# A PSUM bank of its own for preparing work cut in pieces, plain scores 24 units ahead, and the shift in one transfer

### What does this kernel compute?

```python
# x: [16, 512, 128] float32, 16 heads of 8 columns
xn = layernorm(x)
def attention(x):                       # applied to xn
    xn2 = (x - mean) * rsqrt(var + EPS) * ln_g + ln_b
    q, k, v = (xn2 @ W + b for each)    # [B, T, H, 8]
    attn = einsum("bnhd,bmhd->bnmh", q, k) / sqrt(8)
    w = softmax(attn, axis=2)
    return einsum("bnmh,bmhd->bnhd", w, v)
out = x + attention(xn) + ffn(xn)       # ffn: 2 shared experts, top 2 of 8 routed ones
```

### What was edited?

- A bank ps_x is set aside. The output's transpose and the preparing work of later batches go there, cut in two or three pieces, one piece in each of successive steps and ahead of the values of the step. The ring ps_s has 3 slots instead of 4; ps_t keeps 3 and has only scores in the loop.
- ScalarE copies the transposed output from ps_x to o_raw in SBUF; VectorE inverts its sums; the multiplies by them are GpSimd's instead of VectorE's.
- The plain scores run 24 units ahead instead of 32: their 16 units of a group go from step 4 of one group to step 3 of the next. The transpose of the maxima stands at the end of step 4 instead of step 0, and the group that needs its shift starts three steps later instead of seven.
- The shift is moved by one transfer of all four rows instead of one transfer for each.

The bookkeeping of counts and the functions that only renumber units are left out of the diff.

```diff
-    SLOTS_S = 4
+    SLOTS_S = 3
     HALF = T // 2
     PV_LAG = 3
+    LATE = 8
...
+        o_raw = sb("o_raw", [P, T], F32)
...
+        ps_x = ctx.enter_context(nc.psum_tensor("ps_x", [P, T], F32))
...
-        EXTRA = {(0, 6): "vt", (1, 4): "xa", (2, 4): "q", (3, 0): "k", (3, 4): "v"}
+        ASIDE = (("out", 0, 4, 2), ("vt", 0, 7, 2), ("xa", 1, 3, 2), ("q", 2, 1, 3), ("out", 2, 5, 2),
+                 ("k", 3, 0, 3), ("v", 3, 4, 3))
...
+        def aside_piece(b, g, s):
+            for use in aside_uses(b):
+                kind, g0, s0, pieces = use
+                i = (g - g0) * STEPS + s - s0
+                if 0 <= i < pieces:
+                    return kind, i, pieces
+            return None, 0, 0
...
+        def plain_beside(b, g, k):
+            if k >= LATE:
+                return b, g, k - LATE
+            return (b, g - 1, k + LATE) if g else (b - 1, GROUPS - 1, k + LATE)
...
-            def load_shift(g, par, freed):
-                sp.wait_ge(s_freed, freed)
-                for j in range(GROUP):
-                    row = j * ROWS + SHIFT_SLOT
-                    sp.dma_start(q_stack[row:row + 1, g, :].bitcast(F32),
-                                 shift[j * NB:(j + 1) * NB, par, :].bitcast(F32)).then_inc(shift_loaded, 16)
+            def load_shift(g, par, use):
+                sp.wait_ge(s_freed, use + 1)
+                sp.dma_start(q_stack[SHIFT_SLOT:P:ROWS, g, :].bitcast(F32),
+                             shift[:, par, :].bitcast(F32)).then_inc(shift_loaded, 16)
...
+            def finish_output(n, g, par):
+
+                pool.wait_ge(recip_ready, n * 2 + (g // 2 + 1))
+                if not (fixed(n) and n < 2):
+
+                    pool.wait_ge(total_step, (n - 1) * TOTAL)
+                o = o_raw[:, :].rearrange("p (n j r) -> p n j r", n=NB, r=ROWS)
+                for i in range(2):
+                    dst = attn[:, par, :, (g + i) * GROUP * DH:(g + i + 1) * GROUP * DH].rearrange(
+                        "p n (j d) -> p n j d", d=DH)
+                    rb = recip[:, :, :, i:i + 1].broadcast_to([P, NB, GROUP, DH])
+                    pool.tensor_tensor(dst, o[:, :, :, i * PAIR_ROWS:i * PAIR_ROWS + DH], rb,
+                                       ALU.mult).then_inc(attn_done, 1)
...
                 if not at_start(b):
                     gather(b - 1)
+                    finish_output(b - 1, 2, 1 - par)
                     add_up(b - 1, 1 - par)
                 if prepares(b):
                     split_xa(b + 2)
                     split_q(b + 2, par)
+                finish_output(b, 0, par)
+                if prepares(b):
                     split_k(b + 2, par)
...
+            def prepare(kind, n, bank, i, pieces):
+                if kind in ("xa", "vt"):
+                    src = xa if kind == "xa" else vT[:, :].rearrange("p (n q) -> p n q", q=P)
+                    for t in range(i * NB // pieces, (i + 1) * NB // pieces):
+                        mm = pe.transpose(bank[:, t * P:(t + 1) * P], src[:, t, :], ident[:, :])
+                else:
+                    w = "qkv".index(kind)
+                    terms = ((wp_hi, xaT_hi), (wp_hi, xaT_lo), (wp_lo, xaT_hi))
+                    for k in range(i * 3 // pieces, (i + 1) * 3 // pieces):
+                        weight, rows = terms[k]
+                        mm = pe.matmul(bank, weight[:, w, :], rows[:, :], start=(k == 0), stop=(k == 2))
+                return mm
...
+            def prep_aside(kind, n, i, pieces):
+                if i == 0:
+                    wait_inputs(kind, n)
+                    x_free(x_use(kind, n))
+                mm = prepare(kind, n, ps_x[:, :], i, pieces)
+                if i == pieces - 1:
+                    mm.then_inc(x_filled, 1)
+
+            def turn_output(use, pairs, i, pieces):
+                if i == 0:
+                    pe.wait_ge(oT_ready, pairs)
+                    x_free(use)
+                for t in range(i * NB // pieces, (i + 1) * NB // pieces):
+                    mm = pe.transpose(ps_x[:, t * P:(t + 1) * P], oT[:, t * P:(t + 1) * P], ident[:, :])
+                if i == pieces - 1:
+                    mm.then_inc(x_filled, 1)
...
             for G in range(2):
                 pe.wait_ge(stacks_loaded[G], 32)
-                for k in range(UNITS):
+                for k in range(UNITS if G == 0 else UNITS - LATE):
...
                     for s in range(STEPS):
                         scores_turned(b, g, 2 * s)
                         scores_turned(b, g, 2 * s + 1)
-                        if ahead(b, g):
-                            for k in (2 * s, 2 * s + 1):
-                                scores(*s_use(b, par, "unit", g, k), g2, k)
+                        if 2 * s == LATE and ahead(b, g):
+                            pe.wait_ge(stacks_loaded[g2], (b + (1 + (g + 2) // GROUPS)) * 32)
+                        for k in (2 * s, 2 * s + 1):
+                            b1, g1, k1 = plain_beside(b, g, k)
+                            if fixed(b1) and b1 < 0:
+                                scores(LEAD_S - UNITS + k1, (LEAD_S - UNITS + k1) % SLOTS_S, 1, k1)
+                            elif ahead(b1, g1):
+                                scores(*s_use(b1, "unit", g1, k1), (g1 + 2) % GROUPS, k1, s_counts(g1, k1))
+                        kind, i, pieces = aside_piece(b, g, s)
+                        if kind == "out":
+                            turn_output(x_use("out", b, g), b * 2 + g // 2, i, pieces)
+                        elif kind:
+                            prep_aside(kind, b + (1 if kind == "vt" else 2), i, pieces)
...
-                        if s == 0 and not at_end(b, g):
-                            use, at = s_use(b, par, "max", g)
+                        if 2 * s == LATE and not at_end(b, g):
+                            use, at = s_use(b, "max", g)
                             turn_maxima(use, at, (g + 1) % 2, use - 2 if ahead(b, g) else use)
-                        if s == 4 and g % 2 == 0 and not at_start(b, g):
-                            turn_output(*s_use(b, par, "out", g), b * 2 + g // 2)
-                        kind = extra_at(b, g, s)
-                        if kind:
-                            prep(kind, b + (1 if kind == "vt" else 2))
...
             def read_output(b, g):
 
                 act.wait_ge(pv_done, b * (2 * UNITS) + (g + 2) * (2 * NB))
-                if not (fixed(b) and b == 0 and g == 0):
-
-                    act.wait_ge(recip_ready, b * 2 + g // 2)
                 act.activation(oT[:, :], ps_out[:, :], ACT.Copy).then_inc(oT_ready, 1)
+
+            def take_output(use, pairs):
+
+                act.wait_ge(x_filled, use + 1)
+                if not (fixed(pairs) and pairs == 1):
+
+                    act.wait_ge(attn_done, pairs * 2 - 2)
+                act.activation(o_raw[:, :], ps_x[:, :], ACT.Copy).then_inc(x_freed, 1)
...
-            def finish_output(use, at, n, g, par):
-
-                dve.wait_ge(s_filled, use + 1)
-                o = ps_s[:, at, :].rearrange("p (n j r) -> p n j r", n=NB, r=ROWS)
+            def invert_sums(use, pairs):
+
+                dve.wait_ge(x_freed, use + 1)
+                if not (fixed(pairs) and pairs == 1):
+
+                    dve.wait_ge(attn_done, pairs * 2 - 2)
+                o = o_raw[:, :].rearrange("p (n j r) -> p n j r", n=NB, r=ROWS)
                 dve.reciprocal(recip[:, :, :, :], o[:, :, :, DH:2 * PAIR_ROWS:PAIR_ROWS]).then_inc(recip_ready, 1)
-                if not (fixed(n) and n < 2):
-
-                    dve.wait_ge(total_step, (n - 1) * TOTAL)
-                dve.wait_ge(recip_ready, n * 2 + (g // 2 + 1))
-                for i in range(2):
-                    dst = attn[:, par, :, (g + i) * GROUP * DH:(g + i + 1) * GROUP * DH].rearrange(
-                        "p n (j d) -> p n j d", d=DH)
-                    rb = recip[:, :, :, i:i + 1].broadcast_to([P, NB, GROUP, DH])
-                    op = dve.tensor_tensor(dst, o[:, :, :, i * PAIR_ROWS:i * PAIR_ROWS + DH], rb, ALU.mult)
-                op.then_inc(s_freed, 1)
```

More of the change, by code:

```diff
@@ L183, in attention_block @@
         t_freed = sem("t_freed")
+        x_filled = sem("x_filled")
+        x_freed = sem("x_freed")
         pv_done = sem("pv_done")
@@ L186, in attention_block @@
         recip_ready = sem("recip_ready")
+        attn_done = sem("attn_done")
         PARAM_DMAS = 2
@@ L190, in attention_block @@
         block = ctx.enter_context(nc.Block())
-        EXTRA = {(0, 6): "vt", (1, 4): "xa", (2, 4): "q", (3, 0): "k", (3, 4): "v"}
+        ASIDE = (("out", 0, 4, 2), ("vt", 0, 7, 2), ("xa", 1, 3, 2), ("q", 2, 1, 3), ("out", 2, 5, 2),
+                 ("k", 3, 0, 3), ("v", 3, 4, 3))
+        PER_X = len(ASIDE)
         LEAD_KINDS = ("xa", "q", "k", "v", "vt")
         LEAD_T = 2 * len(LEAD_KINDS) - 1
-        PER_T = GROUPS * UNITS + len(EXTRA)
+        PER_T = GROUPS * UNITS + 2
         LEAD_S = 2 * UNITS + 1
```

(144 more changed lines are left out.)

53 lines of the change are left out of this document (23 added, 30 removed).

### What does the profiler show before the change?

One profiled execution on the slowest core, in us unless ns is written; L12 is line 12 of the kernel. 1 busy time (PEld: TensorE's weight loads), 2 busy tenths in 40 slices (PEclk: granted clock), 3 DMA queues, 4 the chain that ended last, 5 costly groups with the idle time before them and its releaser, 6 DMA issues.

```text
span 1183.9 us, 28269 instructions
## 1 busy us (share of the span) xinstructions
PE 1091.3 (92%) x8392; PEld 608.8 (51%) x8392; DVE 999.5 (84%) x1931; ACT 874.6 (74%) x1629; POOL 585.3 (49%) x573
## 2 busy tenths in 40 slices
PE   4489999499999967999999999999999999999997
PEld 2267788378888843333444444444444444444332
DVE  6779976378888866899999999999999999999992
ACT  4355666377777741888888888888888888888886
POOL 0477777333333322274474474474474474474732
PEclk9589999799999985899999999999999999999999
DMA  7033453456666623232332332332332332332420
GB/s 236 32 116 130 163 183 110 133 161 185 183 178 184 186 69 71 47 73 64 83 74 60 84 72 58 85 72 58 85 71 58 85 70 59 86 67 63 106 49 26
DMA packets 111244, 117.67 MB, mean 99 GB/s; under 512 B 11600, under 2 KB 77520, under 8 KB 111184
## 3 DMA queue, kind: packets, MB, share of 16 engines
q1 hardware_dynamic: 102992, 100.14, 33.1%
q0 software_dynamic: 8192, 16.79, 4.7%
HBM read 47.68 MB, written 30.93 MB: 66 GB/s over the span
## 4 chain that ended last, share of the span: by engine, by line
PE 51%; DVE 4%; issue 3%; ACT 3%; POOL 2%; DMA 1%; POOLq 0%; SPq 0%; ACTq 0%; DVEq 0%
PE ps_out L517 20%; PE ps_t L504 20%; PE ps_s L495 4%; DVE maxima L687 3%; PE ps_t L468 1%; ACT probs L647 1%; PE ps_s L468 1%; PE ps_t L486 1%; PE ps_s L526 1%; PE ps_t L487 1%; PE ps_t L488 1%; ACT oT L628 1%; POOL routed L367 1%; DMA q_stack<-q_terms 0%; POOL xaT_lo L398 0%
## 5 line engine op out<-in xcount | busy, mean ns | idle before, releaser
L687 DVE TENSOR_REDUCE maxima<-ps_s 128x1 f32<-128x512 f32 x1024 | 632.9, 678 | 49.7 <-PE ps_s L495 43.9
L647 ACT ACTIVATE probs<-ps_t 128x512 f32<-128x512 f32 x1024 | 543.5, 598 | 62.3 <-PE ps_t L504 58.4
L517 PE MATMUL ps_out<-probs,v_one 128*18 128x256 f32 x4096 | 322.3, 387 | 10.9 <-ACT oT L628 6.6
L504 PE MATMUL ps_t<-q_stack,k_stack 32*128 32x512 f32 x1024 | 308.5, 498 | 0.9 <-ACT probs L647 0.9
L495 PE MATMUL ps_s<-k_stack,q_stack 32*128 32x512 f32 x1024 | 294.2, 504 | 6.9 <-DMA q_stack<-q_terms 5.6
L504 PEld LDWEIGHTS ps_t<-q_stack,k_stack 32*128 32x128 f32 x1024 | 132.5, 182 | 203.5 <-ACT probs L647 83.9
L1142 POOL DMA_INDIRECT slots_dram<-xn,slot_in x128 | 133.4, 1043 | 83.5 <-issue 41.2
L517 PEld LDWEIGHTS ps_out<-probs,v_one 128*18 128x18 f32 x4096 | 69.2, 96 | 138.7 <-ACT probs L647 84.2
L367 POOL DMA_INDIRECT routed<-routed_dram,slot_tile x128 | 122.1, 954 | 37.0 <-issue 35.3
L495 PEld LDWEIGHTS ps_s<-k_stack,q_stack 32*128 32x128 f32 x1024 | 128.8, 185 | 16.2 <-DVE maxima L687 8.0
L1480 POOL TENSOR_TENSOR t_w<-t_w_raw,t_w 128x768 fp32r<-128x768 f32 x39 | 72.2, 1853 | 128.0 <-ACT t_w L1576 128.0
(11 more groups left out here) (177 smaller groups left out, 1624.2 us busy)
## 6 DMA issues: line engine op xcount, KB each, us to landing
k_stack<-k_terms SPq DMA_DIRECT2D x64, 256.0 KB, 3.7
q_stack<-q_terms SPq DMA_DIRECT2D x64, 256.0 KB, 4.1
t_w_raw<-experts_dram SPq DMA_DIRECT2D x39, 384.0 KB, 3.3
t_xt<-slots_dram SPq DMA_DIRECT2D x39, 256.0 KB, 3.7
routed_dram<-t_y_out SPq DMA_DIRECT2D x39, 256.0 KB, 3.3
xn<-x_dram SPq DMA_DIRECT2D x16, 256.0 KB, 5.3
s_xt<-xnT SPq DMA_DIRECT2D x16, 256.0 KB
s_res<-x_dram SPq DMA_DIRECT2D x16, 256.0 KB
```

Source lines behind the costliest of these rows:

```text
L504: pe.matmul(ps_t[:, t_bank(b, off), :], k_stack[rows, g, m * P:(m + 1) * P], q_stack[rows, g, :], start=True, stop=True, tile_position=(j ...
L517: mm = pe.matmul(ps_out[j * ROWS:j * ROWS + 2 * PAIR_ROWS, cols], v_one[:, par, m, g * GROUP + j, c0:c0 + 2 * PAIR_ROWS], probs[:, m, j, c ...
L647: act.activation(probs[:, m, j, :], ps_t[:, t_bank(b, off), :], ACT.Exp).then_inc(t_freed, 1)
L687: dve.tensor_reduce(maxima[:, par, j * NB + n:j * NB + n + 1], ps_s[:, at, :], AX_X, ALU.max).then_inc(s_freed, 1)
```

### What were the times without the change?

| | us |
|---|---|
| median of 3 runs | 1188.74 (1187.47 to 1188.92) |
| the profiled execution | 1185.78, span 1183.9 |
| TensorE busy | 1091.3 (92%) |
| VectorE busy | 999.5 (84%) |
| ScalarE busy | 874.6 (74%) |
| GpSimd busy | 585.3 (49%) |
| plain scores, first and last start | 450.9 and 1156.0 |
| copy of the output on ScalarE, one for two groups | 32 times, from 500.5 to 1177.5 |
| PE ps_out, ps_t and ps_s in the chain that ended last | 20%, 20% and 4% |

### What was expected?

VectorE's 64 row maxima per batch were taken as the floor. About 1.0 + 0.6 us per batch, 24 us over 15 batches, and 2 us from lead less end, took 1188.7 to about 1163 us, range 1148 to 1185.

### Faster or slower?

Change in run time: +3.6%.

The changed kernel takes 1232.14 us (median of 4, 1228.41 to 1232.88) against 1188.51 us before: 1.0361 times as long, 95% interval 1.0344 to 1.0379. It is 43.6 us slower; 1163 us was forecast.

What follows compares the result with a forecast made beforehand.

Steps and rivals of the forecast that it cites:

- the one sentence on the ring: Plain ring: three slots instead of four, with ScalarE's two added copies, expected to leave half of VectorE's idle time over.
- That cutting the lumps saves time: Preparing work in TensorE's order: pieces over 17 of 32 steps cut VectorE's 2.9 us idle, about 0.6 us per batch gained.
- That VectorE is the floor, and its multiplies a gain of 0.98 us per batch: Attention loop: 64 maxima at about 0.62 us bound it; moving two 0.49 us multiplies to GpSimd saves 0.98 us per batch.
- ScalarE's new copies: ScalarE in the loop: two copies of about 0.6 us per batch, a reason why half the idle time stays.
- The shift arrives in time: Shift between groups: three steps, about 3.9 us, instead of seven; one transfer takes about 0.6 us, landing in time, barely.
- the shorter lead: Start of the kernel: the lead is 8 maxima shorter, a gain of 5 us.
- The end: Last groups do 8 units more at VectorE's pace; final normalising gains a copy and slower multiplies: together minus 3 us.
- The prediction's strongest way to the other side: Late shift and ScalarE's copies stalling through the shorter ring cancel the gain, ending near 1195 us; slower given 0.11.
- Its first half: Groups in the loop: the shift lands late in each of 63 groups by some 0.3 us.
- Its second: Shorter ring lets ScalarE's extra copies stall TensorE and with it VectorE by 1 us more per batch.

### Why was the prediction wrong?

The change made the kernel 43.6 us slower (1188.5 to 1232.1), where 1163 us had been forecast.

**The main cause is the fourth slot of the ring of plain scores.** PSUM was full before (4 plain slots, 3 turned, 1 for the output), so the bank for preparing work is that slot. The kernel before with three slots, and nothing else changed but the counting that goes with them, took 1226.1 us: 37.3 us more, or 3.13% (2.91 to 3.35). From 560 to 1160 us TensorE's waits for a slot rose there from 0.8 to 18.6 us and VectorE's for scores from 29.0 to 48.6. The Trainium skill, "PSUM — Partial Sum Buffer", Specifications (TRN2), gives eight banks per partition, and the kernels use all eight. That is also why the slot couldn't be given back to the changed kernel: that it loses as much there isn't measured directly.

How it works: TensorE issues in a fixed order, a step in bursts. It puts two plain scores into the ring and then has values, turned scores and sometimes a projection to do; VectorE needs 0.62 us or so for each. With three slots the second plain score must often wait until VectorE is nearly through. The starts of TensorE's matmuls in the third to the fourteenth batch show where the time of a batch goes (these batches are fuller than the average of all, so 44.6 us and not 43.7):

| us per batch | before | three slots alone | changed kernel, whole lumps | changed kernel |
|---|---|---|---|---|
| between the two plain scores of a step | 2.3 | 5.4 | 4.8 | 3.6 |
| between the two turned scores of a step | 3.5 | 2.3 | 2.2 | 2.4 |
| the rest of TensorE's order | 38.8 | 38.9 | 39.0 | 40.7 |
| sum | 44.6 | 46.6 | 46.0 | 46.6 |

With three slots alone, and in the changed kernel with its preparing work in whole lumps (1225.4 us), the rest of the order is as long as before, and the loss is the time between the plain scores. In the changed kernel itself only 1.3 us of the 2.0 stand there, and the cut work has made the rest 1.9 us longer. The two hide each other: a longer order leaves VectorE more time to empty a slot, and when the cutting is taken back most of the wait for a slot returns. So the slot alone is enough for a loss of this size, and the cutting adds 6.7 us to it; what the cutting would cost beside four slots isn't measured.

**The prediction's step that failed is the one sentence on the ring.** It named "the plain ring has three slots instead of four" only as one of two reasons why half of VectorE's idle time (2.9 us in a batch) would be left over, so the slot could at most keep some 1.45 us per batch from being gained; alone it cost 33.3 us between the first and the last output copy, 2.1 us per batch, and 5.8 before it. It treated 2.9 us of idle time as something that could only shrink. Its sum also took 0.6 us per batch for the other half, which is 1.45; with that the forecast would have been some 13 us lower still. A buffer's slot has no row in the profile: before, its use shows as a wait that is nearly missing, 0.8 us in 4 times.

**That cutting the lumps saves time was wrong in sign.** It does feed VectorE more evenly: with the work in whole lumps VectorE waited 94.0 us for plain scores in the run, with the pieces 62.4. But a lone 512-column piece takes 0.42 us of TensorE's order (a step is 1.41 us instead of 1.02), three in a row 0.89 us together. The prediction set VectorE as the floor and had no term for a longer order of TensorE. With whole lumps again the kernel took 1225.4 us, 6.7 less. Issuing the pieces behind the values instead took 1237.3 us, 5.1 more, so the place isn't it. The Trainium skill, "TensorE: Matmul & The Clock Gate", The mechanism, says that a weight load overlaps running matmuls only when the row group differs. The trace agrees in part: a 128-row load behind the 32-row plain scores, whose rows it shares, shows a gap of 0.25 us. But within a lump of three a 128-row load starts at 964.52 us while the 128-row matmul that started at 964.41 runs for 0.50; there a load overlaps a matmul of the same rows, and the measurement decides. In these rows the gaps stand where one kind of tile follows another, and a piece on its own has two such places.

**That VectorE is the floor, and its multiplies a gain of 0.98 us per batch, was not borne out.** The multiplies did go (none of them on VectorE, 0.42 us each on GpSimd), but VectorE was waiting for more than that afterwards, so nothing of it showed. VectorE is busy 41.5 of 46.1 us, ScalarE 37.7. What sets the pace is TensorE's fixed order together with how much the rings between can hold.

**ScalarE's new copies were not free, as far as a second one tells.** Making each of them twice took 1243.8 us, 11.6 more for 19.3 us of added work. The prediction counted them only as a reason for less gain. What the first copy costs isn't measured: between the turned scores, where the second one shows, the changed kernel has less time than the kernel before.

**The shift arrives in time.** This was right: it is issued in 0.59 us instead of 2.56, and the waits from 560 to 1160 us have none for it. Going back to 32 units ahead made the changed kernel 22.3 us slower (1254.4), so the shorter lead is a gain that hides a part of the loss. The prediction gave it 5 us for the start; the first output copy came 3.0 us later instead. The gain lies in the loop (47.3 us per batch against 46.1), for a reason that stays open, and up to half of it may be stretches at 1.2 GHz and one pause.

**The end cost 5.6 us, not 3.** From the last output copy to the end it is 12.0 us instead of 6.4, since GpSimd's program has the multiplies ahead of 4.6 us of sums that need nothing from them. The prediction had only the last groups' pace, a copy and slower multiplies there.

The prediction's strongest way to the other side ended at 1195 us. Its first half, a shift late by 0.3 us in 63 groups, didn't happen. Its second, that the shorter ring lets ScalarE's copies stall TensorE for 1 us per batch, had the ring in it, but the ring needs no copies to cost 2.1 us per batch; so the direction was seen there and the size was far too small. The parts don't add up: 37.3 for the slot, 6.7 for the cutting, about 11 for the copies and 5.6 at the end are 61, less about 22 for the shorter lead, near 39 of 43.6. They were measured against different kernels, so the sum is a check of sizes, not an account. Not tried: the changed kernel with its multiplies left on VectorE and without a new wait (the run that meant to do so let TensorE wait for the bank, and took 1251.7 us).

### What carries over to other kernels?

A slot of a ring between a bursty producer and a busy consumer is worth what it prevents. Here the profile before showed that only as waits that were nearly zero. Before taking a slot away, run the kernel with one slot less and nothing else. A lump in an in-order engine is paid once and a piece of it each time; cut only where the consumer's wait that goes away is longer than the gaps that come. When work moves to another engine, put it in that engine's program where the end of the kernel doesn't wait behind it.

### What did the runs show that was not expected?

- 24 units ahead instead of 32 is worth up to 22.3 us in the changed kernel (1232.1 against 1254.4), mostly in the loop. No wait for a transfer explains it; the time lies between the two turned scores of a step, 2.4 us per batch against 3.3.
- A ring of three slots instead of four costs 3.1% where VectorE is idle for 2.9 us in 43.7, and makes both sides wait longer.
- GpSimd's multiply of 128 x 128 from SBUF takes 0.42 us where VectorE's from PSUM took 0.285. VectorE's maxima are hardly slower beside it (684 ns against 678).
